# Storing k once, sharing one bank between two groups' values, and spreading one-hot products over three engines

**Profiler page.** One profiled execution on the slowest core, in us unless ns is written; L12 is line 12 of the kernel. 1 busy time (PEld: TensorE's weight loads), 2 busy tenths in 40 slices (PEclk: granted clock), 3 DMA queues, 4 the chain that ended last, 5 costly groups with the idle time before them and its releaser, 6 DMA issues. The chain is left out here.

```text
span 2485.7 us, 54107 instructions
## 1 busy us (share of the span) xinstructions
PE 1900.6 (76%) x16204; PEld 1141.3 (46%) x16204; DVE 1615.7 (65%) x3248; ACT 1231.4 (50%) x2501; POOL 502.2 (20%) x943
## 2 busy tenths in 40 slices
PE   2748888888888876499936768998899898558994
PEld 1402111112111125489934535555555555548994
DVE  5868888888888857734456555555555554774443
ACT  1527777777777763123314345555555554312331
POOL 0410000000000000256623400000000000015662
PEclk9959999999999997589977879999999999758997
DMA  6821111111111100456646911111111110045666
GB/s 171 292 82 43 41 41 43 40 41 42 40 42 42 40 9 0 69 207 226 227 139 196 293 58 54 52 54 55 54 53 54 55 54 18 0 69 188 231 232 208
DMA packets 178194, 239.55 MB, mean 96 GB/s; under 512 B 23934, under 2 KB 134270, under 8 KB 178093
## 3 DMA queue, kind: packets, MB, share of 16 engines
q1 hardware_dynamic: 169389, 220.28, 28.7%
q0 software_dynamic: 8704, 17.98, 2.8%
HBM read 89.38 MB, written 75.91 MB: 66 GB/s over the span
## 5 line engine op out<-in xcount | busy, mean ns | idle before, releaser
L925 DVE TENSOR_REDUCE Aa_neg_max<-Aa_p_max 128x2 f32<-128x1024 f32 x512 | 608.1, 1221 | 93.5 <-PE Aa_p_max L1020 93.3
L993 ACT ACTIVATE Aa_probs<-Aa_p_sc 128x512 f32<-128x512 f32 x1024 | 559.0, 603 | 162.8 <-PE Aa_p_sc L1031 162.8
L566 DVE TENSOR_REDUCE Ba_neg_max<-Ba_p_max 128x1 f32<-128x128 f32 (+3 forms) x512 | 220.8, 483 | 182.5 <-PE Ba_p_max L686 179.9
L649 ACT ACTIVATE Ba_probs<-Ba_p_sc 128x256 f32<-128x256 f32 (+3 forms) x512 | 215.1, 440 | 196.1 <-PE Ba_p_sc L713 195.9
L1043 PE MATMUL Aa_p_ctx<-Aa_probs,Aa_vs 128*9 128x512 f32 x2048 | 270.3, 600 | 11.2 <-ACT Aa_ctx_sb L984 11.0
L1031 PE MATMUL Aa_p_sc<-Aa_qs,Aa_ks 51*128 51x512 bf16 x1024 | 200.3, 388 | 102.3 <-ACT Aa_probs L993 102.3
L1020 PE MATMUL Aa_p_max<-Aa_ks,Aa_qs 48*128 48x512 bf16 x1024 | 202.7, 394 | 55.9 <-DVE Aa_neg_max L925 33.9
L1020 PEld LDWEIGHTS Aa_p_max<-Aa_ks,Aa_qs 48*128 48x128 bf16 x1024 | 49.8, 94 | 321.0 <-issue 170.3
L711 PE MATMUL Ba_p_sc<-Ba_qs,Ba_ks 111*128 111x256 bf16 (+3 forms) x512 | 150.4, 307 | 22.2 <-DMA Ba_qs<-Ba_max_rows 21.7
L685 PE MATMUL Ba_p_max<-Ba_ks,Ba_qs 108*128 108x128 bf16 (+3 forms) x512 | 137.0, 305 | 25.5 <-DMA Ba_ks<-k_rows 23.2
L1031 PEld LDWEIGHTS Aa_p_sc<-Aa_qs,Aa_ks 51*128 51x128 bf16 x1024 | 49.8, 94 | 228.0 <-ACT Aa_probs L993 216.4
(11 more groups left out here) (360 smaller groups left out, 3554.1 us busy)
## 6 DMA issues: line engine op xcount, KB each, us to landing
Fe_slot_gate_up<-all_gate_up SPq DMA_DIRECT2D x68, 512.0 KB
Ge_slot_gate_up<-all_gate_up SPq DMA_DIRECT2D x68, 512.0 KB
Aa_ks<-k_rows SPq DMA_DIRECT2D x128, 96.0 KB
v_strips<-Bp_strips SPq DMA_DIRECT2D x16, 616.0 KB, 5.7
k_rows<-Bp_parts SPq DMA_DIRECT2D x16, 436.5 KB, 3.9
Ba_ks<-k_rows SPq DMA_DIRECT2D x32, 218.2 KB
q_rows<-Ap_parts SPq DMA_DIRECT2D x16, 384.0 KB, 2.6
k_rows<-Ap_parts SPq DMA_DIRECT2D x16, 384.0 KB, 2.6
```

The lines of the kernel that those rows point to most:

```text
L566: last = dve.tensor_reduce(neg_max[:, v, col + r:col + r + 1], p_max[:, m % 2, r, 0:P * (2 * half + r + 1)], AX.X, ALU.max, negate=True)
L649: act.activation(probs[:, prob(v, s), first:SEQ], p_sc[:, bank(v, s), first:SEQ], ACT.Exp)\
L925: dve.tensor_reduce(neg_max[:, v, :, m // TPB, m % TPB], p_max[:, slot(c, m + (m >= TURN))], AX.X, ALU.max, negate=True).then_inc(max_done, 1)
L993: act.activation(probs[:, e % NP, :], p_sc[:, bank(c, e), :], ACT.Exp).then_inc(exps, 1)
```

**Timings so far.**

| what | value |
|---|---|
| median of 3 runs | 2479.17 us (2476.3 to 2479.64) |
| the profiled execution | 2487.55 us, span 2485.7 us |
| busy over the span | PE 76%, DVE 65%, ACT 50%, POOL 20% |
| granted TensorE clock, mean | 0.909 |
| Aa, 200 to 800 us, busy share | PE 81%, DVE 87%, ACT 79% |
| DMA share | 0.15 in Aa; 0.87 to 0.92 in Ap (60 to 120 us) |
| one group of Aa | 11.66 us (from ctx_sb copy at 500.75 to that at 512.41) |
| SP issues in one group of Aa | q 2.22 + 2.11, k 0.82 + 0.81, maxima 1.59, values 0.37 us |
| one DMA issue of q in three (Aa) | 676 ns median, 283 least |
| one pair of groups of Ba | 20.2 us (maxima move at 1617.25, again at 1637.46) |
| stores of one sequence in Ap | q 384, k 384 + 256 + 128, values 288 KB |
| stores of one sequence in Bp | q 384, k 436.5 + 291 + 145.5, values 616 KB |

**Task.**

```python
x = x + attn_a(_layernorm(x), ...)     # x: (16, 512, 128), 16 heads of 8
x = x + ffn(_layernorm(x), ...)
x = x + attn_b(_layernorm(x), ...)     # heads 0-7: strided mask, 8-15: fixed mask
x = x + ffn(_layernorm(x), ...)
...
# attn_a (full attention)
qkv = x_n @ W_qkv + b_qkv
q, k, v = jnp.split(qkv, 3, axis=-1)   # each to (B, 16, T, 8)
scores = jnp.einsum('bhqd,bhkd->bhqk', q, k) * SCALE
scores = scores - jnp.max(scores, axis=-1, keepdims=True)
attn = jnp.exp(scores)
attn = attn / jnp.maximum(jnp.sum(attn, axis=-1, keepdims=True), 1e-12)
ctx = jnp.einsum('bhqk,bhkd->bhqd', attn, v)
return ctx @ W_proj + b_proj
...
# ffn: each token goes to one of 4 macro groups of 2 experts
mv, mi = _topk_normalized(sigmoid(xf @ macro_w), 1)
uv, ui = _topk_normalized(sigmoid(einsum('td,gde->tge', xf, micro_w)), 2)
out = einsum('te,tef,efd->td', w, silu(gate) * up, down_w)
```

**Change tried.** Three parts. (1) The projections store each part of k once. The attention's loads lay the parts out 3, 2 and 1 times: for each block of rows, one DMA for q and one for k. In Ba a group then has six such DMAs where it had four, and in Aa twelve where it had eight. In Bp the strips of the strided groups are stored only as wide as they are used. (2) In Aa the strips are 18 columns wide: an even group has its values in the first 9 and zeros behind, an odd group the reverse. The products of both add up in one bank, and the copy, transposes and division are done once for two groups. (3) In the mixtures the products named are built by ACT (row numbers), POOL (first half of the tile numbers) and DVE (second half), after both one-hot matrices are issued on DVE.

```diff
-        VALS = FIXED_VALS if special else TPB * HG * VC
+        VALS, CW = (FIXED_VALS, VC) if special else (TPB * HG * 2 * VC, 2 * VC)
...
-        n_stores = len(REPEATS) + 2
+        n_stores = 4 if special else 3
...
-                dve.memset(strips[:], 1.0).then_inc(setup, 1)
+                dve.memset(strips[:], 0.0).then_inc(setup, 1)
+                dve.wait_ge(setup, 1)
+                for u in range(2):
+                    for g in range(G):
+                        one = VC * (g % 2) + HD
+                        dve.memset(strips[:, u, g].rearrange("p (t j c) -> p t j c", t=TPB, j=HG)
+                                   [:, :, :, one:one + 1], 1.0)
...
-                r = 0
-                for times in REPEATS:
-                    sp.dma_start(k_by_seq[b][:, r:r + times], parts[:, u, 1, 0:times, :]).then_inc(stored[u], 16)
-                    r += times
+                sp.dma_start(k_by_seq[b], parts[:, u, 1]).then_inc(stored[u], 16)
                 sp.wait_ge(v_copied[u], i + 1)
-                sp.dma_start(v_by_seq[b], strips[:, u]).then_inc(stored[u], 16)
+                if special:
+                    for groups, used in ((slice(0, G // 2), TPB * HG * VC), (slice(G // 2, G), FIXED_VALS)):
+                        sp.dma_start(v_by_seq[b][:, groups, 0:used], strips[:, u, groups, 0:used])\
+                            .then_inc(stored[u], 16)
+                else:
+                    sp.dma_start(v_by_seq[b], strips[:, u]).then_inc(stored[u], 16)
...
-def load_repeated(sp, dst, place, width, q_parts, landed):
+def load_repeated(sp, q_dst, k_dst, place, width, q_parts, k_parts, landed):
+
+
 
     for part, times in enumerate(REPEATS):
-        rows = dst[place:place + HD * times, :, 0:width]
-        sp.dma_start(rows, q_parts[part:part + 1].to_broadcast([times] + list(q_parts.shape[1:])))\
+        rows = slice(place, place + HD * times)
+        sp.dma_start(q_dst[rows, :, 0:width], q_parts[part:part + 1].to_broadcast([times] + list(q_parts.shape[1:])))\
             .then_inc(landed, 16)
+        sp.dma_start(k_dst[rows], k_parts[0:times]).then_inc(landed, 16)
         place += HD * times
...
+        def closes(k, c):
+
+            return c % 2 == 0 and inside(k, c, -1)
+
+        def pair(k, c):
+            return 2 * k + c // 2 - 1
...
-                n, v, use = at(k, c, -1)
+                n, (_, v, use) = pair(k, c), at(k, c, -1)
                 turned = p_max[:, slot(c, TURN), 0].rearrange("p (t j w) -> p t j w", t=TPB, j=HG)
                 dve.wait_ge(ctx_turned, n + 1)
-                dve.tensor_scalar(den[:, 0], turned[:, :, :, HD], EPS_DEN, None, ALU.max).then_inc(norm_step, 1)
+                dve.tensor_scalar(den[:, 0], turned[:, :, :, HD:2 * VC:VC], EPS_DEN, None, ALU.max)\
+                   .then_inc(norm_step, 1)
                 dve.wait_ge(norm_step, 2 * n + 1)
                 dve.reciprocal(den[:, 1], den[:, 0]).then_inc(norm_step, 1)
                 dve.wait_ge(norm_step, 2 * n + 2)
-                dst = ctx_out[:].rearrange("p (b t) c -> p b t c", t=TPB)[:, use, :, v * HG * HD:(v + 1) * HG * HD]
-                dve.tensor_tensor(dst.rearrange("p t (j d) -> p t j d", j=HG), turned[:, :, :, 0:HD],
-                                  den[:, 1].rearrange("p t (j o) -> p t j o", o=1)
-                                  .to_broadcast([P, TPB, HG, HD]), ALU.mult).then_inc(normalised, 1)
+                for z in range(2):
+                    group = v - 1 + z
+                    dst = ctx_out[:].rearrange("p (b t) c -> p b t c", t=TPB)[:, use, :,
+                                                                               group * HG * HD:(group + 1) * HG * HD]
+                    last = dve.tensor_tensor(dst.rearrange("p t (j d) -> p t j d", j=HG),
+                                             turned[:, :, :, VC * z:VC * z + HD],
+                                             den[:, 1, :, :, z:z + 1].to_broadcast([P, TPB, HG, HD]), ALU.mult)
+                last.then_inc(normalised, 1)
...
             def copy_ctx(k, c):
-                n, _, _ = at(k, c, -1)
-                act.wait_ge(products, TPB * (n + 1))
-                wait(act, ctx_turned, n)
+                act.wait_ge(products, TPB * at(k, c)[0])
+                wait(act, ctx_turned, pair(k, c))
                 act.copy(ctx_sb[:], p_ctx[:]).then_inc(ctx_copied, 1)
...
-                if kt == 0:
-                    wait(pe, ctx_copied, n)
+                first = kt == 0 and v % 2 == 0
+                if first:
+                    wait(pe, ctx_copied, (pair(k, c) + 1))
                 for j in range(HG):
-                    last = pe.matmul(p_ctx[VW * j:VW * j + VC, :], vs[v][:, kt, j, :],
-                                     probs[:, exp_place(kt, j) % NP, :], start=(kt == 0), stop=(kt == TPB - 1))
+                    last = pe.matmul(p_ctx[VW * j:VW * j + 2 * VC, :], vs[v][:, kt, j, :],
+                                     probs[:, exp_place(kt, j) % NP, :], start=first, stop=(kt == TPB - 1),
+                                     skip_group_check=True)
                 last.then_inc(products, 1)
...
-                    load_repeated(sp, qs[v], TILE * g, SEQ, q_rows[batch, :, v, :, heads, :], loaded[v])
-                    sp.dma_start(ks[v][TILE * g:TILE * g + DATA].rearrange("p j t -> p (j t)"),
-                                 k_rows[batch, :, v, :, heads, :].rearrange("r d j t -> r d (j t)"))\
-                        .then_inc(loaded[v], 16)
+                    load_repeated(sp, qs[v], ks[v], TILE * g, SEQ, q_rows[batch, :, v, :, heads, :],
+                                  k_rows[batch, :, v, :, heads, :], loaded[v])
...
+        def name_tiles(eng, h):
+            half = slice(h * HALF, (h + 1) * HALF)
+            eng.tensor_tensor(named[:, half, 0], in_slot[:, half],
+                              w["tile_number"][:, half].rearrange("p (t o) -> p t o", o=1)
+                              .to_broadcast([P, HALF, SLOTS]), ALU.mult).then_inc(tile_named[h], 1)
...
+            for h in range(2):
+                half = slice(h * HALF, (h + 1) * HALF)
+                act.wait_ge(in_slot_ready, h + 1)
+                act.activation(named[:, half, 1], in_slot[:, half], ACT.Copy, scale=w["partition"][:, 0:1])\
+                   .then_inc(row_named, 1)
...
-                half = slice(h * HALF, (h + 1) * HALF)
-                dve.tensor_tensor(in_slot[:, half], count_up(SLOTS), own(0, h, SLOTS), ALU.is_equal)\
-                   .then_inc(in_slot_ready, 1)
-                dve.tensor_tensor(in_row[:, half], count_up(P), own(1, h, P), ALU.is_equal)
-                dve.wait_ge(in_slot_ready, h + 1)
-                dve.tensor_scalar(named[:, half, 1], in_slot[:, half], w["partition"][:, 0:1], None, ALU.mult)\
-                   .then_inc(row_named, 1)
+                dve.tensor_tensor(in_slot[:, h * HALF:(h + 1) * HALF], count_up(SLOTS), own(0, h, SLOTS),
+                                  ALU.is_equal).then_inc(in_slot_ready, 1)
+            for h in range(2):
+                dve.tensor_tensor(in_row[:, h * HALF:(h + 1) * HALF], count_up(P), own(1, h, P), ALU.is_equal)\
+                   .then_inc(in_row_ready, 1)
+            dve.wait_ge(in_slot_ready, 2)
+            name_tiles(dve, 1)
...
-            for h in range(2):
-                half = slice(h * HALF, (h + 1) * HALF)
-                pool.wait_ge(in_slot_ready, h + 1)
-                pool.tensor_tensor(named[:, half, 0], in_slot[:, half],
-                                   w["tile_number"][:, half].rearrange("p (t o) -> p t o", o=1)
-                                   .to_broadcast([P, HALF, SLOTS]), ALU.mult).then_inc(tile_named, 1)
+            pool.wait_ge(in_slot_ready, 1)
+            name_tiles(pool, 0)
```

More of the change, by code:

```diff
@@ L316, in add_bias @@
                     for z, g in enumerate(groups):
-                        last = dve.tensor_tensor(strips[0:rows, u, g, 0:tiles * HG * VC]
-                                                 .rearrange("p (t j c) -> p t j c", t=tiles, j=HG)[:, :, :, 0:HD],
+                        first = 0 if special else VC * (g % 2)
+                        last = dve.tensor_tensor(strips[0:rows, u, g, 0:tiles * HG * CW]
+                                                 .rearrange("p (t j c) -> p t j c", t=tiles, j=HG)
+                                                 [:, :, :, first:first + HD],
                                                  product[:, z],
@@ L498, in attend_sparse @@
         norm_step = ph.sem("norm_step")
-        LOADS = len(REPEATS) + 1
+        LOADS = 2 * len(REPEATS)
         MAXU = 2 * HG
@@ L820, in load @@
                 wait(sp, scores, before(UNITS, k, c))
-                load_repeated(sp, qs[v], 0, SEQ, q_rows[batch, :, heads[v]], loaded[v])
-                width = ks[v].shape[2]
-                sp.dma_start(ks[v][0:DATA], k_rows[batch, :, heads[v], :, :, 0:width])\
-                    .then_inc(loaded[v], 16)
```

(41 more changed lines are left out.)

**Estimate beforehand.** The prediction gave each stage its own limit and summed by stage: Aa -13, Ba +28, Bp -14, Ap -1, mixtures -12, together -12 us or 2467 us. It put the likeliest case at 2460 us, range 2430 to 2486.

**Outcome.** The edit cost 1.6% of the run time.

The changed kernel took 2519.16 us (median of four runs, 2514.97 to 2535.34). The kernel before took 2479.4 us in the same comparison. The ratio is 1.0158, with a 95% interval of 1.0126 to 1.0189: the change makes the kernel slower by 1.6%, about 40 us. The profiled execution has a span of 2513.2 us against 2485.7, so the traces hold 27.5 us of those 40.

A forecast was written before the change was run, and what follows sets the result against it.

The forecast's parts named there:

- the largest doubtful term: Masked attention Ba: two further load issues on SP delay the maxima by about 0.9 us a pair, 28 us lost.
- the strongest way to slower: Both attentions: moved maxima bind them, Aa gains nothing, Ba loses 1.3 us a pair; with smaller store gains, 2490 us.
- 25 for sharing a bank: First attention Aa: division, copies and transposes once for two groups save about 0.8 us a pair, 25 us over 32 pairs.
- 12 for SP's queue: First attention Aa: twelve loads instead of eight keep SP busy about 11.2 of 11.66 us a group, leaving 13 us gain.
- 14 forecast: Projection Bp, bound by DMA: stores fall by about a third, a sequence goes from 5.7 to about 4.8 us.
- PE alone, as forecast: Projection Bp: with fewer stores, PE ends the wait at about 4.8 us of a sequence.
- 4.5 us against 1: Projection Ap: only 6% fewer bytes and DVE nearly full, so 1 us gained after the longer setup.
- forecast 6 us each: Mixtures: products leave DVE except one of about 2.4 us, ACT and POOL finish under the comparisons; 12 us for two.

**Why the prediction missed.**

The prediction was 2460 us, range 2430 to 2486, with a chance of 0.14 for slower. The kernel took 2519.2 us. The main cause of the slowdown is the masked attention, which took 714 us instead of 635. There SP issues six loads of a group where it issued four, and the short DMA that carries the row maxima stands behind them in the same queue. Putting only that split of one load into three into the old kernel cost 83 us (2562.6 us).

The masked attention: the step that failed. The prediction saw this mechanism and called it the largest doubtful term, but sized it at 0.9 us in a pair of groups, 28 us in all. It cost 2.6 us a pair and 79 us in all. Three things make up the difference.

- The issues took more: the move of the maxima came 1.30 us later (4.88 us after the first load, before 3.58), not 0.9. Three issues for k took 0.78, 0.67 and 0.72 us. One had taken 0.83.
- The maxima were also used slightly later after their issue, 4.27 us where it had been 4.02. When they were issued early, between the loads, it was 5.02 us.
- The wait of PE grew past two microseconds (2.26 us, before 0.70). Behind 19 of the 31 waits the clock then fell, in one of them to a granted 0.60 over some 4 us, where it had been 1.00: 40 value products took 1.90 us instead of 1.07. The prediction added up waits at a constant clock. With eight filler matmuls put into the wait the clock stayed at 1.00 and the kernel took 2486.5 us; that share is 1.2 of the 2.6 us of a pair, in the mean. By the Trainium skill, "TensorE: Matmul & The Clock Gate", Part 1 (The HAM clock gate), the clock is at half rate after idleness and activity releases it; the trace agrees, with 1.00 ahead of the wait, 0.60 behind it and 1.00 again after.

As for the strongest way to slower that the prediction named: it let the masked attention lose 1.3 us a pair and the first attention gain nothing, for 2490 us. With these two terms and the others as forecast the sum is 2492 us, and smaller store gains only add to it, so the 2490 was added up a little low. The first attention did gain. The masked one alone lost twice what was allowed for.

The first attention Aa: the gain was forecast at 13 us, 25 for sharing a bank less 12 for SP's queue, and 16.5 us was measured. The sum was near by luck, as both terms were wrong. SP did run full as forecast, yet that cost nothing: with k loaded in one piece again, and the shared bank kept, a group took 11.39 us as in the changed kernel, and the stage 730.8 us against 724.9. And sharing was worth 0.22 us a group (11.61 to 11.39), some 14 us and not 25. The term took the division of a pair as 0.8 us saved out of 1.6 held. But the wider division holds DVE for 1.12 us once (515.42 to 516.54), where it had held it for 0.80 us twice, so a pair saves 0.48 us:

```profile
515.42 0.18 DVE L950 TENSOR_SCALAR Aa_den<-Aa_p_max 128x32 f32<-128x32 f32 x1
...
516.54 3.49 DVE L943 TENSOR_REDUCE Aa_neg_max<-Aa_p_max 128x2 f32<-128x1024 f32 x3
```

The projections: right in direction, a little small. Bp was limited by DMA and gained 18.7 us against 14 forecast (15.0 against a second trace of the old code). Between 1340 and 1360 us, in the middle of the stage in both traces, the DMA share went from 0.99 to 0.69, DVE's busy time from 14.61 to 17.53 of 20 us and PE's from 16.86 to 17.76, so the stage ran into its engines as argued. Which of the two now ends the wait was not looked at; PE alone, as forecast, is not shown. Ap gained 4.5 us against 1.

The mixtures: forecast 6 us each, measured 2.6. The forecast took the 4.34 us of a DVE product as work of DVE, and let the product of POOL finish under the comparisons. The rows show DVE and POOL taking turns instead. First the kernel before, then the kernel after:

```profile
2221.70 4.42 DVE L1465 TENSOR_TENSOR Ge_in_row<-all_count,Ge_slot_row 128x4096 bf16<-128x4096 f32 x1
2221.86 7.93 POOL L1524 TENSOR_TENSOR Ge_named<-Ge_in_slot,all_tile_number 128x2176 bf16<-128x2176 bf16 x1 [137.01 <-DVE Ge_in_slot L1463]
2226.04 4.34 DVE L1467 TENSOR_SCALAR Ge_named<-Ge_in_slot,all_partition 128x2176 bf16<-128x2176 bf16 x1
```

```profile
2253.81 4.76 DVE L1498 TENSOR_TENSOR Ge_in_slot<-all_count,Ge_slot_row 128x2176 bf16<-128x2176 f32 x2
...
2256.31 5.93 POOL L1289 TENSOR_TENSOR Ge_named<-Ge_in_slot,all_tile_number 128x2176 bf16<-128x2176 bf16 x1 [137.67 <-DVE Ge_in_slot L1498]
2258.49 12.38 DVE L1501 TENSOR_TENSOR Ge_in_row<-all_count,Ge_slot_row 128x4096 bf16<-128x4096 f32 x2
```

```profile
L1501 DVE TENSOR_TENSOR Ge_in_row<-all_count,Ge_slot_row x2: 4412/6228/8044, 2258.5 to 2266.5; 128x4096 bf16<-128x4096 f32 x2
```

(The last line has the least, median and most in ns of the tile in_row after the change.) POOL's product ends 3.7 us after the DVE operation that had begun before it, in both kernels (2229.79 behind 2226.12, 2262.24 behind 2258.57), though it is listed with 7.93 and 5.93 us. A DVE operation that begins during POOL's product ends as if it had begun at POOL's end: the DVE product before at 0.6 us behind it (2230.38), the comparison of 8.04 us after at 4.3 us behind it (2266.53), near its usual 4.41. The other mixture has the same times. So a DVE product that left DVE gave back 0.6 us and not 4.34. The saving came from elsewhere: the chain from the first comparison to the last product, 22.0 us before and 19.4 after, loses one of two POOL products (3.7) and two DVE products (1.2) and gains one of 2.41 us.

With k stored and loaded as before, the rest of the change, narrower strips included, made the kernel slightly faster: 2470.7 us, 0.9963 times the kernel before.

**What to carry to other kernels.**

Count DMA issues and not only bytes, on a queue that also carries a small transfer for which an engine waits: here two more issues of about 0.7 us ahead of it cost 2.6 us in each of some 31 rounds. Where a chain already ends in such a wait, ask for each added microsecond also what TensorE's clock does behind it, and price the matmuls that follow at the lower level. Moving the small transfer ahead in the queue, or giving PE filler matmuls while it waits, each brought back about two fifths of the 79 us; moving the issue to a busy engine made it worse. And before work is moved off one engine, look at whether its listed time is work: of 4.34 us of a DVE product, 3.7 were a wait for POOL's product beside it.

**What the runs showed of the hardware.**

- How long one DMA issue held SP did not follow its bytes. In Ba k in one piece of 192 KB took 0.83 us and its smallest piece, of 32 KB, 0.72 us; the smallest piece of q, also 32 KB, took 0.31 us, the values, of 72 KB or more, 0.35 us. Which property of a transfer sets it was not tried. By the Trainium skill, "DMA: Bandwidth & Descriptors", section "Issuing engines are not separate DMA queues", issuing from several engines saves only the sequencer's time, which is usually small beside the transfer. The trace agrees that ACT's queue made no landing faster (5.5 us against 4.1). The issue was here too the smaller part, 0.7 us beside 4, but it stood on the critical path: the split cost 83 us in the old kernel.
- Behind waits of PE of some 2.2 us the clock fell in 19 of 31 cases, at a cost of 1.2 us a wait in the mean; behind waits of 1.7 us in 7 of 31, behind waits of 0.7 us in none. Filler matmuls on PE repaid themselves.
- A DMA of 12 KB took 3.9 to 5.5 us from issue to landing beside the loads of a group, longest in a queue of its own while SP issued loads. The same kind of DMA, of 12.9 KB, in the other step of a pair landed in 2.4 us, in the changed kernel as in the one before. What makes the difference stays open. A rule that bears on it is in the same page of the Trainium skill, "DMA: Bandwidth & Descriptors", section "Rules for kernel authors": a transfer whose outermost dimension is small is confined to as few engines. No run here shows on which engines the pieces of q and k and the maxima ran.
- In the one-hot code of the mixtures DVE and POOL took turns: a comparison of 4096 columns took 8.04 us instead of 4.41 when POOL's product had begun first, and POOL's product took 7.93 us, 3.7 of them its own, when the comparison had begun first. ACT's product slowed no comparison by itself: one of 2176 columns kept its 2.42 us beside it.
